# A GRU over four lanes and its logits: the order of half and full lanes, and where single units stand

### What does this kernel compute?

```python
x = emb_table[input_ids]                      # 2048 rows x 50 steps, 12501 x 128 table
xp = einsum('bth,hk->btk', x, kernel) + b_i   # 384 gate columns
def step(h, xt):
    rec = h @ rec_kernel + b_r
    z = sigmoid(xz + rz)
    r = sigmoid(xr + rr)
    hh = tanh(xh + r * rh)
    h_new = z * h + (1.0 - z) * hh
last = hs[row, length - 1]                    # length from the mask
logits = last @ emb_table.T                   # 2048 x 12501
```

### What does the change do?

The list of blocks becomes: lane 0 in halves alone (100 half blocks); lane 1 in turn with halves of lane 2 (50 full, 50 half); halves of lane 3 in turn with lane 2 (25 half, 25 full); the rest of lane 3 in halves (75 blocks). That is 325 blocks. Only the blocks from the third stretch on use the high and low parts. The first stretch carries no units. In the second a full block carries one unit ahead of the candidate's rows and one behind them, a half none; in the third a full block carries the same, a half two ahead; in the last each half carries one ahead, and each third half one more behind. 50 pairs again stay for the end. Where a half is followed by a half, VectorE makes the state's high and low part right behind the state, not behind the next block's scaling.

```diff
--- before.py
+++ after.py
@@ -37,7 +37,10 @@
     split: bool = False
     parts: int = 0
     vocab: int = -1
-    pair: int = -1
+    front: range = range(0)
+    behind: range = range(0)
+    early: bool = False
+    at_once: bool = False
 
 
 @dataclass
@@ -52,15 +55,39 @@
 def schedule(T):
 
 
-    lanes = [(lane, 0, LANE) for lane in range(LANES)]
-    a, b = (3, 0, HALF), (3, HALF, HALF)
-    order = [lanes[0], lanes[1]] * T + [lanes[2], a, lanes[2], b] * (T // 2) + [a, b] * (T - T // 2)
-    return order, 2 * T, lambda g: g >= 2 * T, [range(0, 4), range(4, 6), range(6, 8)]
+
+    def halves(lane):
+        return [(lane, 0, HALF), (lane, HALF, HALF)]
+
+    half = T // 2
+    order = halves(0) * T
+    second = len(order)
+    for i in range(T):
+        order += [(1, 0, LANE), halves(2)[i % 2]]
+    third = len(order)
+    a, b = halves(3)
+    for i in range(T - half):
+        order += [halves(3)[i % 2], (2, 0, LANE)]
+    fourth = len(order)
+    gone = [order.count(h) for h in (a, b)]
+    for i in range(gone[1], T):
+        order += [b, a] if gone[0] + i - gone[1] < T else [b]
+
+    def units(g):
+        if g < second:
+            return 0, 0, False
+        if g < third:
+            return (1, 1, False) if order[g][2] == LANE else (0, 0, False)
+        if g < fourth:
+            return (1, 1, False) if order[g][2] == LANE else (2, 0, True)
+        return 1, int((g - fourth) % 3 == 2), False
+
+    return order, third, units, [range(2 * lane, 2 * lane + 2) for lane in range(LANES)]
 
 
 def plan(T, chunks):
 
-    order, split_from, carries, groups = schedule(T)
+    order, split_from, units, groups = schedule(T)
     RING = 8
     taken = [0] * (2 * LANES)
     latest = [-1] * (2 * LANES)
@@ -96,21 +123,29 @@
         if wanted[g]:
             parts += 1
             b.parts = parts
+    for b, after in zip(blocks, blocks[1:]):
+        b.at_once = b.parts > 0 and b.width == HALF and after.width == HALF
     for i in range(len(chunks)):
         blocks[4 * i].vocab = i
 
 
-    pairs, carriers = [], [g for g in range(len(blocks)) if carries(g)]
+    unit = 0
+    for g, b in enumerate(blocks):
+        front, behind, b.early = units(g)
+        b.front, b.behind = range(unit, unit + front), range(unit + front, unit + front + behind)
+        unit += front + behind
+    assert unit % 2 == 0
+    pairs = []
     for group in groups:
         for i, (v0, width) in enumerate(chunks):
             for h in group:
-                u = len(pairs)
-                pairs.append(Pair(2 * h, v0, width, blocks[latest[h]].parts if i == 0 else 0))
-                if u < len(carriers):
-                    assert latest[h] < carriers[u] and carriers[u] > 4 * len(chunks) - 4
-                    blocks[carriers[u]].pair = u
+                parts = blocks[latest[h]].parts if i == 0 else 0
+                for b in blocks:
+                    if 2 * len(pairs) in (*b.front, *b.behind):
+                        assert blocks.index(b) > max(latest[h], 4 * len(chunks) - 4)
+                pairs.append(Pair(2 * h, v0, width, parts))
     assert len(pairs) == 2 * LANES * len(chunks)
-    return blocks, pairs, len(carriers)
+    return blocks, pairs, unit // 2
 
 
 def gru_logits(nc, ids, mask, emb, w_in, w_rec, bias, out):
@@ -454,8 +489,9 @@
                 nc.tensor.matmul(bank[:, 0:even], low, embT_hi[:, bass.ds(pair.v0, even)],
                                  start=False, stop=True).then_inc(s_unit, 1)
 
-            def unit_beside(u, j):
-
+            def unit_beside(w):
+
+                u, j = w // UPP, w % UPP
                 pair = pairs[u]
                 if u == 0:
                     pe.wait_ge(s_lo, len(CHUNKS))
@@ -495,14 +531,12 @@
                     add_low(z_bank, low, 0).then_inc(s_z_in, 1)
                 if b.vocab >= 0:
                     vocabulary(b.vocab)
-                if b.pair >= 0:
-                    unit_beside(b.pair, 0)
-                    if b.width < LANE:
-                        unit_beside(b.pair, 1)
+                for w in b.front:
+                    unit_beside(w)
                 pe.wait_ge(s_scaled, g + 1)
                 add_rows(c_bank, b, 2, False).then_inc(s_turned, 1)
-                if b.pair >= 0 and b.width == LANE:
-                    unit_beside(b.pair, 1)
+                for w in b.behind:
+                    unit_beside(w)
 
             for g, b in enumerate(blocks):
                 step(g, b)
@@ -572,14 +606,13 @@
                 nc.scalar.activation(z_bank, z_bank, ACT.Sigmoid, bias=zr_bias[:, 0:1]).then_inc(s_z, 1)
                 if b.vocab >= 0:
                     high_part(b.vocab)
-                if b.pair >= 0 and b.width < LANE:
-                    for j in range(UPP):
-                        copy_unit(b.pair, j, x_ps[:, j])
+                if b.early:
+                    for w in b.front:
+                        copy_unit(w // UPP, w % UPP, x_ps[:, w % UPP])
                 act.wait_ge(s_turned, g + 1)
                 nc.scalar.activation(new, c_bank, ACT.Tanh, bias=bias_sb[:, 0, 2:3]).then_inc(s_cand, 1)
-                if b.pair >= 0 and b.width == LANE:
-                    for j in range(UPP):
-                        copy_unit(b.pair, j, x_ps[:, j])
+                for w in (*(() if b.early else b.front), *b.behind):
+                    copy_unit(w // UPP, w % UPP, x_ps[:, w % UPP])
 
             for g, b in enumerate(blocks):
                 gate(g, b)
@@ -703,7 +736,7 @@
                 dve.wait_ge(s_r, g + 1)
                 nc.vector.scalar_tensor_tensor(out=c_bank, in0=c_bank, scalar=bias_sb[:, 1, 2:3], in1=r,
                                                op0=ALU.add, op1=ALU.mult).then_inc(s_scaled, 1)
-                if g > 0 and blocks[g - 1].parts:
+                if g > 0 and blocks[g - 1].parts and not blocks[g - 1].at_once:
                     state_parts(g - 1, blocks[g - 1])
                 dve.wait_ge(s_z, g + 1 + SETS)
                 nc.vector.tensor_tensor(kept_b, z, h, ALU.mult).then_inc(s_kept, 1)
@@ -714,6 +747,8 @@
                 dve.wait_ge(s_kept, g + 1)
                 dve.wait_ge(s_new, g + 1)
                 nc.vector.tensor_tensor(h, kept_b, c_bank, ALU.subtract).then_inc(s_state, 1)
+                if b.at_once:
+                    state_parts(g, b)
 
             for g, b in enumerate(blocks):
                 update(g, b)
```

### What did one profiled run look like?

How to read it: one execution, slowest core, us unless ns; L and a number is a source line. 1 busy time by engine, 2 the same in 40 slices (tenths; PEclk the granted TensorE clock), 3 DMA queues, 4 the chain that set the end, 5 groups by cost and what they waited for, 6 DMA issues and landing times.

```text
span 1203.4 us, 17546 instructions
## 1 busy us (share of the span) xinstructions
PE 1064.3 (88%) x6031; PEld 805.5 (67%) x6031; DVE 796.0 (66%) x1481; ACT 693.8 (58%) x1203; POOL 765.9 (64%) x812
## 2 busy tenths in 40 slices
PE   7968777777777777778899999999999999999997
PEld 6864444444444444444588888888888888888775
DVE  5745555555555555555677777888877787777654
ACT  3443444444444444344477777777777788888643
POOL 0017777777777777777777777777777777664000
PEclk9989999999999999999999999999999999999999
DMA  8986565656565656565588999989988999998698
GB/s 251 351 324 176 165 175 167 175 167 176 166 176 167 174 168 175 166 175 166 163 252 290 295 295 293 295 295 294 294 293 293 296 292 328 322 308 280 246 361 333
DMA packets 127495, 294.29 MB, mean 245 GB/s; under 512 B 18096, under 2 KB 33456, under 8 KB 127408
## 3 DMA queue, kind: packets, MB, share of 16 engines
q0 software_dynamic: 51200, 157.34, 44.7%
q1 hardware_dynamic: 76208, 135.84, 31.8%
HBM read 171.30 MB, written 121.81 MB: 244 GB/s over the span
## 4 chain that ended last, share of the span: by engine, by line
PE 53%; POOL 31%; issue 11%; DMA 4%; DVE 1%; ACT 0%; SPq 0%; DVEq 0%; ACTq 0%
POOL gathered L369 31%; PE x_ps L452 7%; PE x_ps L453 6%; PE x_ps L454 6%; PE r_ps L419 3%; PE r_ps L432 3%; PE z_ps L432 3%; PE c_ps L419 2%; PE z_ps L419 2%; PE r_ps L436 2%; PE c_ps L432 2%; PE c_ps L436 2%; PE c_ps L433 2%; PE r_ps L433 2%; PE z_ps L436 2%
## 5 line engine op out<-in xcount | busy, mean ns | idle before, releaser
L369 POOL DMA_INDIRECT gathered<-gate_table,index x800 | 764.0, 955 | 336.7 <-issue 234.1
L570 ACT ACTIVATE table_rows<-r_ps,zr_bias 128x512 f32<-128x512 f32 (+1 forms) x250 | 151.2, 605 | 199.9 <-PE r_ps L427 162.6
L704 DVE SCALAR_TENSOR_TENSOR c_ps<-c_ps,bias_sb,table_rows 128x512 f32<-128x512 f32 (+1 forms) x250 | 162.7, 651 | 131.7 <-PE c_ps L427 99.0
L572 ACT ACTIVATE z_ps<-z_ps,zr_bias 128x512 f32<-128x512 f32 (+1 forms) x250 | 144.2, 577 | 183.3 <-PE z_ps L427 143.6
L562 ACT ACTIVATE logits<-x_ps,nan_row 128x512 f32<-128x512 f32 (+1 forms) x325 | 214.5, 678 | 41.9 <-PE x_ps L454 29.2
L709 DVE TENSOR_TENSOR table_rows<-z_ps,state 128x512 f32<-128x512 f32 (+1 forms) x250 | 145.0, 580 | 113.7 <-ACT z_ps L572 113.5
L419 PE MATMUL r_ps<-ident,gathered 128*128 128x128 f32 x800 | 107.4, 247 | 119.0 <-issue 107.2
L713 DVE SCALAR_TENSOR_TENSOR c_ps<-z_ps,table_rows 128x512 f32<-128x512 f32 (+1 forms) x250 | 147.7, 591 | 62.6 <-ACT table_rows L579 60.4
L419 PEld LDWEIGHTS r_ps<-ident,gathered 128*128 128x128 f32 x800 | 84.7, 141 | 138.0 <-issue 131.2
L716 DVE TENSOR_TENSOR state<-table_rows,c_ps 128x512 f32<-128x512 f32 (+1 forms) x250 | 145.3, 581 | 26.0
L579 ACT ACTIVATE table_rows<-c_ps,bias_sb 128x512 f32<-128x512 f32 (+1 forms) x250 | 149.7, 599 | 16.1 <-PE c_ps L419 16.1
(11 more groups left out here) (97 smaller groups left out, 1535.5 us busy)
## 6 DMA issues: line engine op xcount, KB each, us to landing
out_dram<-logits SPq DMA_DIRECT2D x192, 512.0 KB, 4.2
gate_table<-table_rows SPq DMA_DIRECT2D x24, 768.0 KB, 5.2
gathered<-gate_table,index POOLq DMA_INDIRECT x800
emb_rows<-in_L_rec_emb_table_dram SPq DMA_DIRECT2D x48, 256.0 KB, 5.5
out_dram<-logits SPq DMA_DIRECT2D x8, 213.0 KB, 3.7
logits<-in_r_input_ids_dram SPq DMA_DIRECT2D x1, 400.0 KB, 5.1
logits<-in_r_input_mask_dram SPq DMA_DIRECT2D x1, 400.0 KB, 6.2
gate_table<-table_rows SPq DMA_DIRECT2D x2, 192.0 KB, 9.4
```

The source lines that it names most:

```text
L369: nc.gpsimd.indirect_dma_start(tile_rows(slot, n).bitcast(F32), None, table, bass.IndirectOffsetOnAxis(ap=index[:, tile, b.t:b.t + 1], axi ...
L570: nc.scalar.activation(r, r_bank, ACT.Sigmoid, bias=zr_bias[:, 1:2]).then_inc(s_r, 1)
L704: nc.vector.scalar_tensor_tensor(out=c_bank, in0=c_bank, scalar=bias_sb[:, 1, 2:3], in1=r, op0=ALU.add, op1=ALU.mult).then_inc(s_scaled, 1)
```

### How fast was the old version?

| what | before |
|---|---|
| profiled execution's time | 1205.26 us |
| its span | 1203.4 us |
| TensorE matmuls busy | 1064.3 us (88%) |
| VectorE busy | 796.0 us (66%) |
| ScalarE busy | 693.8 us (58%) |
| GpSimd busy | 765.9 us (64%), 800 gathers with a mean of 0.955 us each |
| idle of GpSimd just before gathers | 336.7 us, 234.1 us of it put down to issue |
| fp32 matmul of the reset gate with the state | 206 instructions, mean 631 ns, two for a block |
| matmul of a unit (three for a unit) | 404, 391 and 388 ns |
| chain that ended last | PE 53%, POOL 31%, issue 11%, DMA 4% |

### What happened to the run time?

The kernel now needs 1.8% more time.

The kernel with the change takes 1227.7 us (median of 8 runs, 1226.68 to 1228.81), beside 1206.28 us for the kernel before in the same comparison. The ratio is 1.0181, 95% interval 1.017 to 1.0192: 21.4 us slower. The profiled execution of after has a span of 1225.4 us, 22.0 us more than before's 1203.4 us.

A forecast was written before the change was run, and what follows sets the result against it. It took GpSimd's gathers at 1.25 us as the main pace, and VectorE's chain in the last stretch. 98 + 258 + 395 + 188 + 233 + 75 = 1247 us, a few less for overlapping waits: 1243 us, range 1190 to 1270.

The forecast's parts named there:

- The parts in VectorE's chain: Last stretch, 75 halves: parts directly behind the state make a chain of about 3.1 us a block, 233 us instead of 188.
- TensorE and GpSimd would need only 2.5 us: Last stretch, 75 halves: without VectorE's chain, these two engines would need only 2.5 us a block.
- Lane 0 in halves: First stretch: two gathers 2.5 us a block, some more where a vocabulary chunk is turned; 258 us.
- the first 98: Opening term of both sums, ahead of the first stretch: 98 us.
- Lane 1 with halves of lane 2: Second stretch: six gathers are 7.5 us, waits behind a unit and two copies make it 7.9 us, 50 times, 395 us.
- The mixed stretch: Third stretch, lane 2 with halves of lane 3: as the mixed stretch of before, 7.5 us, 25 times, 188 us.
- the end: After the last blocks: the 50 pairs left, limited by their stores, stay at 75 us.
- The kernel before as 98 + 508 + 376 + 146 + 75 = 1203 us: Kernel before, split: 98, then full lanes 508, mixed 376, halves with two units 146, left pairs 75 us.
- The strongest way to the other side: Second and last stretch both keep GpSimd's pace (375 and 190 us), kernel ends at 1184 us; chance of faster 0.20.

### Why was the prediction right, and where its terms were off?

The main cause of the measured loss is the place of the parts. In the last stretch, 75 half blocks of lane 3, VectorE makes high and low part right behind the state, ahead of the next block's scaling. That closes a chain of scaling, candidate's rows and tanh, candidate, state, cast, low part, of 3.14 us in the trace; the stretch takes 3.15 us a block. The chain sets the pace in two of three blocks. In the third, behind a block with a second unit, TensorE's own work takes about as long. With the parts put back behind the scaling, and nothing else undone, the stretch takes 202.3 us instead of 236.2, and the kernel 1195.6 us beside 1208.8 for the kernel before on the same chip: a ratio of 0.989 instead of 1.018. In one execution with the parts at once in only the first 37 of the 75 blocks, these took 3.17 us each and the other 38 took 2.70. The parts moved alone, in the kernel before, made it 1.1% slower. So the change is two changes: an order that gains about 1.1%, and a place of the parts that takes about 2.9% (1.0181/0.9891).

Point by point:

- **The parts in VectorE's chain, about 3.1 us a block, 233 us.** Right: 3.15 us and 236.2 us. The steps added up to 3.11 us, and the chain in the trace of after is 3.14 us. The sum held because it went by the order of instructions on VectorE and not by its busy share, which stays at 75%. Its single steps were less exact: from the scaling to the end of the tanh it had 1.37 us where 1.45 us pass up to the candidate, and from state to cast 0.50 us where 0.45 us pass. Neither figure stands in the rows that it named, and the two errors cancel in part. It also took the chain to hold in every block, and it holds in two of three.
- **"TensorE and GpSimd would need only 2.5 us" there.** This step failed, in a comparison that did not enter the sum. With the parts put back TensorE is full and the stretch runs at 2.70 us a block: 2.49 us for a block behind one with a single unit, but 3.13 us for each third one, behind a second unit, whose reset sigmoid comes late. What the parts cost is thus 33.9 us (236.2 to 202.3) and not the 45 us (233 to 188) that the prediction had.
- **Lane 0 in halves, 258 us after the first 98.** Somewhat too high. The first stretch is paced by GpSimd's gathers: 81 in 100 us, and 2.50 us a block. The first 100 blocks end at 340.7 us, where 356 us was forecast, 15 us too high. The few longer blocks, those with a vocabulary chunk, were absorbed and did not slow the pace: 2.50 us is just two gathers at 1.25 us. And the first block writes its state at 93.2 us already, ahead of the 98 us from which the forecast counted.
- **Lane 1 with halves of lane 2, 7.9 us for two blocks, 395 us.** Mis-sized: 7.64 us and 382.0 us. The wait behind the two copies is there, as the chain of waits of after shows below, but costs less than estimated. This is 13 us too high. With the 15 us of the first stretch and three terms that were together 7 us too low, it makes the 22 us by which the sum of 1247 us lies above the span of 1225.4 us.
- **The mixed stretch 188 us, the end 75 us.** Right: 189.3 us and 77.1 us.
- **The kernel before as 98 + 508 + 376 + 146 + 75 = 1203 us.** The total fits by luck. The trace has 495 us for the first stretch (from 98 to 592.9), then 383.8, 149.6 and 77.0 us: one term is 13 us too high and the other three are together 13 us too low.
- **The strongest way to the other side, 1184 us.** It needed GpSimd's pace in the second and the last stretch. The order without the moved parts came to 1195.6 us, beside 1208.8 us for the kernel before, so part of that way was open, and it was the moved parts that closed it.

The chain of waits of after between 400 and 450 us, from one block's copies to the next one's in the second stretch (start, us, what):

```profile
406.35 1.26 ACT logits L596 x2
408.09 0.50 DVE c_ps L737
409.35 0.93 PE r_ps L462 x2
410.27 0.86 PE c_ps L462 x2
411.43 0.93 PE z_ps L462 x2
413.49 0.48 issue
413.97 1.26 ACT logits L596 x2
```

From copies to copies the chain takes 7.62 us (413.97 - 406.35). It goes through both copies, the half block's scaling and all three fp32 products of the full block, and it lies only 0.12 us above what six gathers need at 1.25 us. So this stretch is almost at GpSimd's pace, and there was little to win in it.

Why does the order gain? The kernel before has carried 83 pairs of units by its 650th gather (by proportion, 250/300 of the 100 pairs of its second stretch); the new one carries 100 by then at the same time, 912 us, because its second stretch uses TensorE time that had been idle beside the gathers (78% busy before in the first stretch, 94% after in the second). The last 150 gathers then have 50 pairs beside them instead of 67, and take 202.3 us instead of 213.6 when the parts stay behind the scaling. That this shift of units is the cause, and not the halves as such, was read from the traces and not run by itself.

### What carries over to other kernels?

On an engine that works in order, ask of each instruction not only when its own input is ready but what stands behind it: work that nobody waits for soon belongs in a gap of the engine, here the wait for the tanh, and not at the end of a chain that goes on with the next block. Such a cost is found by adding starts to starts around one block until the chain closes; the busy share does not show it (VectorE was 75% busy while it set the pace, and 84% when it did not). And if a change has two parts, time each alone: here a gain of 13 us lay under a loss of 34.

### What did the runs show of the hardware?

- VectorE's instructions overlap their neighbours slightly when nothing waits between them: the low part takes 0.42 us in the rows, but the next instruction starts 0.35 us behind its start (1023.97 to 1024.32). Where the next one reads the result, the step is longer than the duration: candidate 0.43 us, its successor 0.54 us behind it. Chains are therefore summed from starts.
- GpSimd's gather keeps one cadence wherever it does not wait for its buffers to come free, 0.95 us and then 0.30 us of issue, 1.25 us in all: 80 or 81 in 100 us, beside a DMA share of 0.60 in the kernel before and of 0.63 to 0.90 after. In the last stretch it waits for TensorE, and 64 to 72 are issued in 100 us.
- A TensorE that is full by its matmuls' records is not at one fixed load. In the last stretch its weight loads are busy 35.77 us of 40 (89%) in the kernel before and 83.97 us of 100 in the new order with the parts behind the scaling, and in both the matmuls are at 100%. With the parts at once the weight loads are at 71.9% and the matmuls at 87.4%. The Trainium skill says in Perfetto Trace Analysis, in its opening note, that matmul busy time is a bad metric for the distance to the roofline because matmuls are pipelined, and that weight-load busy time should be used beside MFU, the share of its peak rate that TensorE's matmuls reach. The traces here agree that the weight loads tell apart what the matmul rows show as equally full (84% and 89%).
